# A decoder layer on one core: first query and key projections by pairs of batches, and the engines' call lists in a new order

**Trace summary.** How to read it: one execution, slowest core, us unless ns; L and a number is a source line. 1 busy time by engine, 2 the same in 40 slices (tenths; PEclk the granted TensorE clock), 3 DMA queues, 4 the chain that set the end, 5 groups by cost and what they waited for, 6 DMA issues and landing times.

```text
span 257.4 us, 4952 instructions
## 1 busy us (share of the span) xinstructions
PE 240.8 (94%) x1840; PEld 152.7 (59%) x1840; DVE 158.8 (62%) x287; ACT 127.3 (49%) x273; POOL 138.7 (54%) x173
## 2 busy tenths in 40 slices
PE   7899999999999998867899999999999999999993
PEld 7655766556656666544445667566566566565562
DVE  1889647687798989886489976327145182322124
ACT  2355565577577876752575354315333343523230
POOL 4257464632319969796689941273453635433230
PEclk9999999999999999996899999999999999999999
DMA  5996996932030303000040000004030000000004
GB/s 174 381 326 195 166 231 195 164 81 68 6 121 12 118 4 105 25 0 0 0 125 0 0 3 1 0 3 123 1 99 26 0 3 0 0 3 0 0 0 166
DMA packets 15104, 18.81 MB, mean 73 GB/s; under 512 B 1448, under 2 KB 12776, under 8 KB 15080
## 3 DMA queue, kind: packets, MB, share of 16 engines
q1 hardware_dynamic: 15080, 18.49, 26.6%
HBM read 15.21 MB, written 3.15 MB: 71 GB/s over the span
## 4 chain that ended last, share of the span: by engine, by line
PE 79%; DVE 6%; ACT 4%; POOL 4%; issue 3%; DMA 2%; SPq 0%; DVEq 0%; ACTq 0%; POOLq 0%
PE bank L1245 38%; PE bank L1411 16%; PE bank L1301 4%; PE bank L1299 4%; PE bank L1303 3%; PE bank L1317 3%; PE bank L1482 2%; DMA X<-in_x 2%; PE bank L1369 2%; ACT PT L616 2%; PE bank L1480 1%; POOL arena L440 1%; PE bank L1334 1%; DVE XN L1211 1%; PE bank L1353 1%
## 5 line engine op out<-in xcount | busy, mean ns | idle before, releaser
L1034 DVE SCALAR_TENSOR_TENSOR QK<-bank,QK 128x512 f32<-128x512 f32 x32 | 22.0, 689 | 60.6 <-PE bank L1245 59.6
L464 POOL TENSOR_TENSOR QK<-QK 128x512 f16<-128x512 f32 x24 | 27.8, 1158 | 56.3 <-ACT QK L645 56.3
L655 ACT ACTIVATE QK<-bank 128x512 f32<-128x512 f32 x32 | 19.0, 595 | 60.9 <-PE bank L1245 60.9
L1245 PE MATMUL bank<-xTh,Wa 128*128 128x512 f16 x128 | 40.5, 379 | 0.6 <-DVE xTl L1059 0.6
L1245 PE MATMUL bank<-xTh,Wb 128*128 128x512 f16 x128 | 40.7, 379 | 0.0
L440 POOL TENSOR_TENSOR arena<-Ys,qx 128x640 f32<-128x640 f32 x16 | 25.4, 1589 | 5.7 <-ACT qx L698 5.7
L1245 PE MATMUL bank<-xTl,Wb 128*128 128x512 f16 x64 | 24.3, 379 | 0.0
L1245 PE MATMUL bank<-xTl,Wa 128*128 128x512 f16 x64 | 24.3, 379 | 0.0
L960 DVE TENSOR_REDUCE mx<-bank 128x8 f32<-128x1024 f32 x16 | 19.5, 1220 | 7.5 <-PE bank L1334 7.4
L1411 PE MATMUL bank<-Wa,QK 128*128 128x256 f16 x192 | 23.6, 273 | 0.0
L1411 PE MATMUL bank<-Wb,QK 128*128 128x256 f16 x192 | 23.3, 273 | 0.0
(11 more groups left out here) (145 smaller groups left out, 484.2 us busy)
## 6 DMA issues: line engine op xcount, KB each, us to landing
arena<-in_codes SPq DMA_DIRECT2D x6, 384.0 KB
arena<-in_ker SPq DMA_DIRECT2D x2, 1024.0 KB, 12.6
QK<-qk_scratch SPq DMA_DIRECT2D x8, 256.0 KB, 6.0
arena<-in_ctx SPq DMA_DIRECT2D x2, 768.0 KB, 8.5
qk_scratch<-Wa SPq DMA_DIRECT2D x12, 128.0 KB, 3.0
arena<-in_gu_scale SPq DMA_DIRECT2D x6, 256.0 KB
QK<-qk_scratch SPq DMA_DIRECT2D x8, 128.0 KB, 5.8
out<-XN SPq DMA_DIRECT2D x4, 256.0 KB, 2.4
```

What stands on the lines that cost most here:

```text
L464: g_.tensor_tensor(il[:, u % IR], val[:, u % VR], ih[:, u % IR], ALU.subtract).then_inc(s_il, 1)
L655: s_.activation(val[:, u % VR], bank[2 * (u % 2)][:, :], ACT.Gelu_apprx_tanh, scale=1.0 / W_GAIN).then_inc(s_gel, 1)
L1034: v_.scalar_tensor_tensor(out=val[:, u % VR], in0=bank[2 * (u % 2) + 1][:, :], scalar=UP_SCALE, in1=val[:, u % VR], op0=ALU.mult, op1=ALU. ...
L1245: ins = mmul(out, a(c), w(c), start=(n == 0), stop=(n == 3 * len(chunks) - 1))
```

**Starting point.**

- Time, median of 2 runs: 260.55 us (259.7 to 261.39)
- The profiled execution's own time: 259.13 us
- Its span in the profile: 257.4 us
- TensorE (PE) busy: 240.8 us, 94%
- VectorE (DVE) busy: 158.8 us, 62%
- GpSimd (POOL) busy: 138.7 us, 54%
- ScalarE (ACT) busy: 127.3 us, 49%
- TensorE's share of the chain that ended last: 79%
- Mean granted TensorE clock: 0.986

**Computes.**

```python
# x, ctx: (8, 128, 256) float32
def attn(x, Wq, Wk, Wv, Wo):                     # 16 heads of 16
    q, k, v = x @ Wq, x @ Wk, x @ Wv             # each then (B, T, 16, 16)
    scores = einsum('bthd,bshd->bhts', q, k) * tril(ones((T, T)))
    a = softmax(scores / T ** 0.5, axis=-1)      # masked scores are 0, not -inf
    return einsum('bhts,bshd->bthd', a, v).reshape(B, T, 256) @ Wo

def xattn(k, v, q, ssm_kernel, D):               # 16 groups of 8 channels, L = 256
    kv = einsum('bhil,bhjl->bijhl', k, v)
    y = causal_convolution(kv, ssm_kernel) + kv * D     # by FFT in the reference
    return einsum('bijhl,bhil->bjhl', y, q)

def ffn(x):                                      # 256 -> 2048 -> 256, 4-bit weights with scales
    gate, up = x @ Wg.T, x @ Wu.T
    return (gelu_tanh(gate) * up) @ Wd.T

x = x + attn(layernorm(x))
x = x + xattn(ctx, ctx, layernorm(x))
x = x + ffn(layernorm(x))
```

**Patch.** The helpers of the early sections take one batch, pair or bank at a time, and the loops that called them are written out. The query and key projection of the first four batches is taken in two halves of 256 columns, of which the first needs only the first pair of x (`qk_pair`); the last four batches keep 512 columns (`qk_half`). `WARM`, the numbers of `keep_busy` matmuls ahead of the first three steps, falls from 18, 4, 6 to 13, 2, 1. The SyncE list has another order of transfers: the second x transfer and the large third one come ahead of the weights of key and value, the first half of ctx comes ahead of the key weights, and the second half, the output weights and the `minus` rows come later. The lists of all engines, up to the point where the feed-forward units run in a regular loop, have a new order; no call of theirs is added or left out beyond the halves.

The core of the diff: the transfers,

```diff
-        WARM = (18, 4, 6)
+        WARM = (13, 2, 1)
...
-            load_x(0, 1)
-            load_w(0)
-            load_x(1, 1)
-            load_w(1)
-            load_x(2, 2)
-            load_w(2)
...
 
                 load_codes(sp, j)
 
+            load_x(0, 1)
+            load_x(1, 1)
+            load_w(0)
+            load_x(2, 2)
+            load_ctx(0)
+            load_w(1)
+            load_skip()
+            load_w(2)
+            load_toeplitz(0)
+            load_toeplitz(1)
+            load_ctx(1)
+            store_qk(0, 0, 0)
+            store_qk(0, 0, 1)
+            store_qk(0, 1, 0)
+            store_qk(0, 1, 1)
+            pack_qk(0, 0)
+            pack_qk(0, 1)
+            early_codes(0)
+            store_qk(1, 0, 0)
+            store_qk(1, 0, 1)
+            store_qk(1, 1, 0)
+            load_wo()
+            store_qk(1, 1, 1)
+            fill_minus()
             max_rows(0)
+            pack_qk(1, 0)
+            pack_qk(1, 1)
+            early_codes(1)
             max_rows(1)
-            early_codes(1)
+            early_codes(2)
             max_rows(2)
-            early_codes(2)
             max_rows(3)
+            early_codes(3)
             max_rows(4)
-            early_codes(3)
             max_rows(5)
             max_rows(6)
```

```diff
-            weight_hi(0)
-            weight_hi(1)
-            x_hi(0)
-            weight_hi(2)
-            q_hi(0)
-            x_hi(1)
-            v_out(0)
-            q_hi(1)
-            v_out(1)
...
 
+            weight_hi(0)
+            x_hi(0)
+            weight_hi(1)
+            weight_hi(2)
+            x_hi(1)
+            v_out(0)
+            q_hi(0, 0)
+            q_hi(0, 1)
+            x_hi(2)
+            v_out(1)
+            x_hi(3)
+            q_hi(0, 2)
+            v_out(2)
+            v_out(3)
+            q_hi(0, 3)
+            q_hi(1, 0)
+            q_hi(1, 1)
+            q_hi(1, 2)
+            q_hi(1, 3)
+            v_out(4)
+            v_out(5)
+            v_out(6)
...
                 v_.bn_aggr(out=mv[:, b, :], in_=stats[:, b, :]).then_inc(s_mv[ln], 1)
 
+            def stats_x(b):
+
+                if b in (0, 2, 4):
+                    ve.wait_ge(s_x[b // 2], 16)
+                ln_stats(0, b)
+
+            def apply_x(b):
+
+                ln_apply(0, b, 2 * (b // 2) + 2 if b < 4 else B)
+
             def ln_apply(ln, b, n):
...
                                  ALU.subtract).then_inc(s_wl, 1)
 
-            for b in range(4):
-                if b % 2 == 0:
-                    ve.wait_ge(s_x[b // 2], 16)
-                ln_stats(0, b)
-            for pr in range(2):
-                for b in (2 * pr, 2 * pr + 1):
-                    ln_apply(0, b, 2 * pr + 2)
...
                                         in1=T[:, h, 0:P], op0=ALU.mult, op1=ALU.add).then_inc(s_tdiag, 1)
-
-            x_lo(0)
-            x_lo(1)
-            ve.wait_ge(s_x[2], 16)
-            for b in range(4, B):
-                ln_stats(0, b)
-            weight_lo(2)
-            q_lo(0, 0)
-            ln_apply(0, 4, B)
-            ln_apply(0, 5, B)
-            q_lo(0, 1)
-            ln_apply(0, 6, B)
-            ln_apply(0, 7, B)
...
                 codes_join(j)
 
+            stats_x(0)
+            stats_x(1)
+            stats_x(2)
+            apply_x(0)
+            stats_x(3)
+            apply_x(1)
+            stats_x(4)
+            apply_x(2)
+            apply_x(3)
+            x_lo(0)
+            weight_lo(0)
+            stats_x(5)
+            stats_x(6)
+            weight_lo(1)
+            stats_x(7)
+            x_lo(1)
+            weight_lo(2)
+            apply_x(4)
+            apply_x(5)
+            apply_x(6)
             skip_tap(0)
+            apply_x(7)
             skip_tap(1)
+            q_lo(0, 0)
+            q_lo(0, 1)
             x_lo(2)
             x_lo(3)
+            q_lo(0, 2)
             skip_tap(2)
-            q_lo(0, 2)
+            products(0)
             skip_tap(3)
+            q_lo(0, 3)
+            q_lo(1, 0)
             skip_tap(4)
+            q_lo(1, 1)
             skip_tap(5)
-            products(0)
+            q_lo(1, 2)
...
```

```diff
-            def transpose_x(g):
-
-                for pr in range(2 * g, 2 * g + 2):
-                    if g == 0:
-                        keep_busy(WARM[pr])
-                    for b in (2 * pr, 2 * pr + 1):
-                        pe.wait_ge(s_xn[0], b + 1)
-                        if pr >= 2 and b % 2 == 0:
-                            pe.wait_ge(s_xtl, pr - 1)
-                        for c in range(2):
-                            last = t_.transpose(bank[pr % 2][:, 256 * (b % 2) + P * c:256 * (b % 2) + P * c + P],
-                                                XN[:, b, P * c:P * c + P], ident[:, :])
-                    last.then_inc(s_xt, 1)
+            def transpose_x(pr):
+
+                if pr < 2:
+                    keep_busy(WARM[pr])
+                for b in (2 * pr, 2 * pr + 1):
+                    pe.wait_ge(s_xn[0], b + 1)
+                    if pr >= 2 and b % 2 == 0:
+                        pe.wait_ge(s_xtl, pr - 1)
+                    for c in range(2):
+                        last = t_.transpose(bank[pr % 2][:, 256 * (b % 2) + P * c:256 * (b % 2) + P * c + P],
+                                            XN[:, b, P * c:P * c + P], ident[:, :])
+                last.then_inc(s_xt, 1)
 
             def three(out, ah, al, bh, bl, chunks):
 
@@ -1246,38 +1309,41 @@
                         n += 1
                 return ins
 
-            def project_qk(g):
-
-                pe.wait_ge(s_xtl, 2 * g + 2)
-                for n in range(4):
-                    if g:
-                        pe.wait_ge(s_qkl, n + 1)
-                    k, m = n // 2, n % 2
-                    pe.wait_ge(s_wl, k + 1)
-                    three(bank[2 + n][:, :],
-                          lambda c: wqkvh[:, c, k, P * m:P * m + P], lambda c: wqkvl[:, c, k, P * m:P * m + P],
-                          lambda c: xTh[:, c, HALF * g:HALF * g + HALF], lambda c: xTl[:, c, HALF * g:HALF * g + HALF],
-                          range(2)).then_inc(s_qk, 1)
-
-            def project_v(g):
-
-                for b in range(4 * g, 4 * g + 4):
-                    if b == 0:
-                        pe.wait_ge(s_wl, 3)
-                    if b >= 2:
-                        pe.wait_ge(s_vs, b - 1)
-                    three(bank[6 + b % 2][:, 0:D],
-                          lambda c: xTh[:, c, P * b:P * b + P], lambda c: xTl[:, c, P * b:P * b + P],
-                          lambda c: wqkvh[:, c, 2, :], lambda c: wqkvl[:, c, 2, :], range(2)).then_inc(s_v, 1)
-
-            transpose_x(0)
-            keep_busy(WARM[2])
-            project_qk(0)
-            transpose_x(1)
-            project_v(0)
-            project_qk(1)
-            project_v(1)
-            pe.wait_ge(s_qkl, 8)
+            def project_qk(n, t0, t1):
+
+                k, m = n // 2, n % 2
+                return three(bank[2 + n][:, t0 % HALF:t0 % HALF + t1 - t0],
+                             lambda c: wqkvh[:, c, k, P * m:P * m + P], lambda c: wqkvl[:, c, k, P * m:P * m + P],
+                             lambda c: xTh[:, c, t0:t1], lambda c: xTl[:, c, t0:t1], range(2))
+
+            def qk_pair(n, pr):
+
+                if pr == 0:
+                    if n == 0:
+                        keep_busy(WARM[2])
+                    pe.wait_ge(s_xtl, 1)
+                    pe.wait_ge(s_wl, n // 2 + 1)
+                    project_qk(n, 0, 256)
+                else:
+                    pe.wait_ge(s_xtl, 2)
+                    project_qk(n, 256, 512).then_inc(s_qk, 1)
+
+            def qk_half(n):
+
+                pe.wait_ge(s_xtl, 4)
+                pe.wait_ge(s_qkl, n + 1)
+                project_qk(n, HALF, 2 * HALF).then_inc(s_qk, 1)
+
+            def project_v(b):
+
+                pe.wait_ge(s_xtl, b // 2 + 1)
+                if b == 0:
+                    pe.wait_ge(s_wl, 3)
+                if b >= 2:
+                    pe.wait_ge(s_vs, b - 1)
+                three(bank[6 + b % 2][:, 0:D],
+                      lambda c: xTh[:, c, P * b:P * b + P], lambda c: xTl[:, c, P * b:P * b + P],
+                      lambda c: wqkvh[:, c, 2, :], lambda c: wqkvl[:, c, 2, :], range(2)).then_inc(s_v, 1)
 
             reader = {6: (s_vs, B), 7: (s_vs, B)}
...
             def convolve(h, lc):
 
+                if h == 0 and lc == 0:
+                    pe.wait_ge(s_qkl, 8)
...
+            transpose_x(0)
+            transpose_x(1)
+            qk_pair(0, 0)
+            qk_pair(1, 0)
+            qk_pair(2, 0)
+            qk_pair(3, 0)
+            project_v(0)
+            qk_pair(0, 1)
+            qk_pair(1, 1)
+            qk_pair(2, 1)
+            project_v(1)
+            transpose_x(2)
+            transpose_x(3)
+            qk_pair(3, 1)
+            project_v(2)
+            project_v(3)
+            qk_half(0)
```

(194 more changed lines are left out.)

270 lines of the change are left out of this document (117 added, 153 removed).

**Effect.** Slower: a run takes 2.9% more time than it did.

The kernel after took 265.23 us (median of 11 runs, 262.72 to 267.7), the kernel before 257.93 us (median of 10, 255.8 to 261.39). The ratio is 1.0286 with a 95% interval of 1.0245 to 1.0327: 7.3 us slower. Ratios leave out the executions that took over 1.5% more than the fastest of the same kernel. The profiled execution of after has a span of 262.4 us.

What follows compares the result with a forecast made beforehand. The prediction took TensorE to bound the kernel almost everywhere. From 260.5 us it took 0.6 us for the head and 1.5 us for the middle, the tail unchanged, giving about 258.4 us, range 254.5 to 262.0.

Steps and rivals of the forecast that it cites:

- The head: First 12 us: first projection at 10.7 us, 1.4 us earlier, about 0.8 us of waits between pairs; net gain 0.6 us.
- The clock in the head: Before 10 us: 12 fewer warming calls idle TensorE, projections at half speed, about 265.5 us; over 2% slower given 0.06.
- The middle: 60 to 125 us: new call order changes only which waits remain, taking 1.5 us off 9.1 us of idle time.

Runs made afterwards that it cites:

- the first four experiments: New head alone (ratio 1.0014), new lists alone (1.0226), step 3's decoding put back late in the kernel after (1.0138), that decoding moved early in the kernel before (1.0154).

**Why the prediction was wrong.**

The prediction said 258.4 us, with 254.5 to 262.0 us as the range and 0.06 for slower by over 2%. It was 265.2 us, 2.9% slower. The prediction took its 2.1 us of gain off 260.5 us, the median of two executions of before; against the median of ten, 257.9 us, its 258.4 us is no gain at all.

**The head, 0.6 us of gain forecast: the start was right, the waits were put too low, the net was near zero.** The first projection was put at 10.7 us and came at 10.57, where it had been at 12.13. Halving the matmuls to 256 columns cost nothing: one every 0.11 us. Waits of 0.8 us between the pairs were expected, and they were 1.52 us: 0.19 us for the key weights and 1.33 us for the value weights, which VectorE began to split only at 14.2 us. The first convolution came 0.52 us earlier, with a value projection of 0.65 us put off behind it. A kernel with only the head changed took 258.73 us, 1.0014 times before (0.9967 to 1.0061).

**The clock in the head, the strongest rival: it did not happen.** There were twelve warming matmuls fewer (`keep_busy`), and the granted clock was 1.00 in every stretch up to 60 us. That this rival's 265.5 us lies close to the measured time is chance.

**The middle, 1.5 us of gain forecast: this step failed, in sign and in its ground.** The prediction said that the new order of calls "changes no duration, only which of the waits between 60 and 125 us remain". Durations did change: VectorE's same 287 instructions took 165.2 us in place of 158.8. And TensorE's idle time from 29 to 140 us rose from 9.6 to 15.0 us. A kernel with the old head and only the new lists took 263.95 us, 1.0226 times before (1.0147 to 1.0305), so the loss sits in the lists.

**The main cause of the measured outcome is the new order of the lists behind the first convolution, and one call in them makes up about half of the loss: VectorE's decoding of weight step 3.** It was moved from 120 us, where VectorE had gaps, to 93.6 us. There VectorE is busy for 9.44 of 10 us (90 to 100 us), and GpSimd is in its long products. The decoding took 5.44 us instead of 1.75, and TensorE stood 2.13 us behind it. Put back late in the kernel after, with GpSimd's two scaling calls of that step, it brought the time from 1.0286 to 1.0138 of before (1.0076 to 1.0201), 261.5 us. Moved early by itself in the kernel before, it took that from 258.5 to 261.6 us, 1.0154 (1.0067 to 1.0242).

Why it takes three times as long there is read from the traces, not isolated by a run. The same decoding of step 2, in the same execution, took 1.79 us at a time when GpSimd stood idle. Beside GpSimd's products a shift of 0.25 us that started inside one took 1.63 us and ended 0.12 us after it. The Trainium skill, "SBUF — State Buffer", section "SBUF: two separate sides", says that VectorE and GpSimd share a pair of SBUF ports under an exclusive lock. It says that a VectorE operation takes the pair when it runs in a two-port mode or has two SBUF inputs while GpSimd's reads SBUF, and that whichever engine starts first keeps it for its whole instruction. By that rule, the trace agrees in the ends: 96.19 us behind 96.07, 97.16 behind 97.05. The row maxima, which read PSUM, kept to 1.22 us throughout, and a sum over one SBUF tile kept to its 1.21 us wholly inside a product. In which mode the shifts ran, no run here shows.

**The other half, about 1.4%, is not settled.** With the decoding late TensorE still waits for row maxima, 3.1 us in all, where it had been 0.2 us before the change. Two waits make up most of it, and both stand in the kernel after as well. The one, 1.48 us, is behind three VectorE products of 128x320 that took 3.55 us beside GpSimd's weight scaling, and 1.28 us in a kernel where GpSimd was idle beside them. The other, 1.39 us, is behind a product of 128x256 (`o_sb`) that took 1.40 us in place of 0.42, again beside the scaling. So the same stretching is the candidate here, but no run took either wait away. Five other kernels, each with one to five calls moved on top of the late decoding, came out at 1.0158 to 1.0386 of before, none better than 1.0138; the second wait stayed at 1.39 us in all five, and near the place of the first TensorE stood 1.49 to 4.81 us for a maximum. In one of them a decoding moved behind its maximum freed 2.3 us, and the next waits took it back. In another, a maximum's rows sent ahead of 768 KB of codes and scales left VectorE idle for 4.14 us.

Some of this half goes with the clock. Ten of thirteen executions of before beside the first four experiments had a mean granted clock of 0.993 or 1.000, while the four of the kernel with only the new lists, beside them, had 0.985 to 0.987 (those of after, measured apart, 0.967 to 0.992). With the decoding late the kernel took 261.1 to 261.6 us at 0.984 to 0.987, where before took 259.1 to 260.0 us in its executions at 0.986 and 0.987. So at a like clock 1 to 2.5 us are left of the 3. No run changed the clock alone, and the lower clock may itself follow from TensorE's waits.

What could have been read in the profile before: from 60 to 120 us VectorE was busy for 51.01 of 60 us, GpSimd for 41.46, and TensorE for 52.69. That stretch has two nearly full engines and a third at 69%, so a reordered list has little to win there and a call drawn in has much to lose. VectorE's new list takes `decode_codes(3)` up across some two dozen calls into it.

**What to carry to other kernels.**

Before trusting a new order of calls, list the calls that cross from a stretch where an engine has gaps into one where it has none, and price each at the duration it takes beside the other engines there, not at the one it has alone. Compare the busy total of each engine before and after: with the same instructions, a higher total was here the sign that they ran against another engine. And where a list was laid out as a whole, do not expect moves of a few calls in it to add up: of six such kernels here, all made from the kernel after, one got faster, and none of the five further moves on top of it gained anything.

**What the runs showed of the hardware.**

- Some VectorE operations on SBUF stretch beside GpSimd products: 0.25 to 1.63 us for an int32 shift of 128x192, 0.34 to 0.81 us for a skip tap of 128x128 (1.64 us in two of the kernels), 0.49 to 1.85 us for a product of 128x320. The profile counts that time as busy, so the engine looks well used while it stands. The 128x1024 maximum, which reads PSUM (1.22 us), did not stretch, and neither did the 128x1024 sum over an SBUF tile (1.21 us, at 88.22 us inside a product that ran from 87.98 to 89.56 us).
- The time of this kernel goes in steps with the granted clock. Executions of before beside the first four experiments took 256.4 to 257.4 us at a mean clock of 1.000, 258.4 to 259.2 us at 0.993, and 259.9 and 260.1 us at 0.986 and 0.979. In the profiled execution of before the mean granted clock was 0.86 from 110 to 120 us and 0.79 from 120 to 130 us, so some 7 us of these were at the lower level, 1.2 GHz; the longest idle time of TensorE ahead of it was 2.15 us, at 116.68 us. This was not isolated by a run.
